# A masked-attention and feed-forward tail ordered by a tick table, with softmax denominators from TensorE

### Which function is being tuned?

```python
x = x + xattn0(...)                                   # 16 heads, 256 wide, 1024 tokens of 2 batches
x = x + experts(layernorm(x))                         # top-2 of 8 experts
# the tail, which is what the change touches:
h = layernorm(x)
q = heads(h @ Wq); k, v = heads(ctx @ Wkv)            # 16 heads of 16, 64 keys
attn = where(mask, -FMAX, q k^T * 0.25)
attn = softmax1(attn)                                 # denominator: sum(exp(a - m)) + exp(0 - m), m = max(a, 0)
x = x + (attn @ v) @ Wproj + bproj
h = layernorm(x)
hidden = h @ W1 + b1                                  # 256 -> 1024
imag = w_imag * sin(theta + 0.1 * hidden)
q = hidden + (cos(theta) * w_real + sin(theta) * w_imag) * imag * 0.1
x = x + relu(q) @ W2 + b2
```

### What does the change do?

The step loop is replaced by a table: each kind of work has a first tick, a distance and a count, and attention and feed-forward of each group have base ticks of their own. Each engine's list is sorted by tick. The attention's TensorE work takes one of two bank pairs in turn. GpSimd's two passes over the scores go: VectorE subtracts the maximum, and the weights stay undivided. The denominators come from TensorE: a matmul with ones over the turned weights (32 rows each) onto one that adds exp(-max); VectorE takes the reciprocal of 128x512 twice a group and multiplies it with the values' result, in place of ScalarE's copy. `turns` and `mixed` get eight buffers in place of four, the loads of Wproj, W1 and W2 are issued after the first gathers have landed, four tiles' gathers stand ahead of the constants on GpSimd, and the output is stored in eight pieces.

```diff
-    NBUF, FS = 8, 4
-    SB, TB, HB, YB = 0, 2, 4, 6
-    FIRST, LAST = -8, 8 * (G - 1) + 19
+    NBUF, FS, FW = 8, 8, 4
+    HB, YB = 4, 6
     b1, theta, wr, wi = (vecs[n] for n in ("L1_ffn_b1", "L1_ffn_quantum_phases", "L1_ffn_quantum_weights_real",
                                            "L1_ffn_quantum_weights_imag"))
 
-    def at(s, first, count=1):
-
-        for j in range(count):
-            g, r = divmod(s - first - j, 8)
-            if r == 0 and 0 <= g < G:
-                return [(g, j)]
-        return []
-
-    def two_at(s, first):
-
-        return [(g, 2 * i + j) for i in range(2) for g, _ in at(s, first + 2 * i) for j in range(2)]
+
+    PLAN = {
+        "gather": (-60, 29, 4), "pow2": (41, 0, 1), "pow3": (187, 0, 1), "shift": (-12, 4, 4), "badd": (62, 0, 1),
+        "b2add": (230, 0, 1), "comb": (-97, 10, 4), "agg2": (-64, 0, 1), "nb": (-54, 0, 1), "min": (-17, 4, 4),
+        "top": (-17, 5, 4), "ptd": (9, 5, 4), "div": (44, 6, 2), "addat": (72, 0, 2), "st3": (73, 1, 4), "agg3": (83, 0, 1),
+        "stage3": (91, 0, 1), "whole": (121, 13, 8), "frac": (121, 13, 8), "mix": (131, 13, 8), "add2": (255, 2, 2),
+        "stage2": (-48, 0, 1), "h2t": (-32, 0, 1), "qt": (-21, 0, 1), "exp": (-5, 9, 4), "pta": (6, 9, 4),
+        "eout": (27, 0, 1), "h3t": (109, 0, 1), "u": (120, 13, 8), "sin": (132, 13, 8), "relu": (150, 12, 8),
+        "turn2": (-26, 0, 1), "projq": (-25, 1, 2), "sc": (-16, 10, 4), "T": (29, 6, 4), "eT": (48, 0, 1), "val": (50, 6, 2),
+        "po": (71, 2, 2), "turn3": (114, 0, 1), "hid": (135, 11, 8), "sec": (182, 13, 8),
+    }
+    ATTENTION, FEED = (0, 109, 227, 345), (0, 118, 236, 344)
+    FEED_KINDS = ("hid", "u", "whole", "frac", "sin", "mix", "relu", "sec", "add2")
...
+    def tick(kind, g, i):
+        return (FEED if kind in FEED_KINDS else ATTENTION)[g] + PLAN[kind][0] + i * PLAN[kind][1]
+
+    TICKS = sorted({tick(k, g, i) for k in PLAN for g in range(G) for i in range(PLAN[k][2])})
+
+    def due(kind, s):
+        return [(g, i) for g in range(G) for i in range(PLAN[kind][2]) if tick(kind, g, i) == s]
+
+
+    USES = [(kind, g, i) for s in TICKS for kind in ("turn2", "projq", "sc", "T", "eT", "val", "po", "turn3")
+            for g, i in due(kind, s) if (kind, i) not in (("projq", 1), ("val", 0), ("po", 1))]
+    PLACE = {u: n for n, u in enumerate(USES)}
+
+    def bank(kind, g, i=0):
+        if (kind, i) == ("val", 0):
+            kind = "eT"
+        return 2 * (PLACE[(kind, g, i)] % 2)
...
+            for i in range(NBUF):
+                sp.wait_ge(gathered[i], 16)
+            sp.dma_start(bproj[:], a["L1_xattn_bproj"].partition_broadcast(P)).then_inc(p_loaded, 16)
...
-            def shift(g, j):
-                pool.wait_ge(s_top, 2 * (4 * g + j) + 2)
-                nc.gpsimd.tensor_tensor(score[:, j], score[:, j], top[:, j, :].unsqueeze(2).to_broadcast([P, HEADS, CTX]),
-                                        ALU.subtract).then_inc(shifted, 1)
-
-            def normalise(g, j):
-                pool.wait_ge(summed, 4 * g + j + 1)
-                nc.gpsimd.tensor_tensor(score[:, j], score[:, j], den[:, j, :].unsqueeze(2).to_broadcast([P, HEADS, CTX]),
-                                        ALU.mult).then_inc(normed, 1)
...
+            for n in range(4):
+                gather(n)
...
+            for j in range(4):
+                pool.wait_ge(const, 11 + j)
+                nc.gpsimd.affine_select(out=pad_map[:, :, :, :, :], in_=pad_map[:, :, :, :, :], compare_op=ALU.not_equal, fill=1.0,
+                                        base=-32 * j, pattern=[[-4, 2], [-8, 2], [-1, 4], [0, DH]],
+                                        channel_multiplier=1).then_inc(const, 1)
+            for s in TICKS:
+                for g, j in due("gather", s):
+                    if g > 0:
+                        gather(4 * g + j)
...
+            def pair_free(kind, g, i=0):
+                n = PLACE[(kind, g, i)]
+                if n < 2:
+                    return
+                kind, g, i = USES[n - 2]
+                if kind == "turn2":
+                    pe.wait_ge(out2, g + 1)
+                elif kind == "projq":
+                    pe.wait_ge(q_out, g + 1)
+                elif kind == "sc":
+                    pe.wait_ge(s_min, 4 * g + i + 1)
+                elif kind == "T":
+                    pe.wait_ge(t_act, 4 * g + i + 1)
+                    pe.wait_ge(t_dve, 4 * g + i + 1)
+                elif kind == "eT":
+                    pe.wait_ge(o_out, 2 * g + 1)
+                elif kind == "val":
+                    pe.wait_ge(o_out, 2 * g + 2)
+                elif kind == "po":
+                    pe.wait_ge(p_added, 2 * g + 2)
+                else:
+                    pe.wait_ge(out3, g + 1)
...
             def turn(g, j):
-                n = 4 * g + j
-                pe.wait_ge(normed, n + 1)
-                wait(pe, t_act, n)
-                wait(pe, t_dve, n)
-                wait(pe, out3, g)
+                pe.wait_ge(exped, 4 * g + j + 1)
+                pair_free("T", g, j)
                 for k in range(8):
-                    mm = nc.tensor.transpose(ps[:, TB + k // 4, (k % 4) * P:(k % 4) * P + P],
+                    mm = nc.tensor.transpose(ps[:, bank("T", g, j) + k // 4, (k % 4) * P:(k % 4) * P + P],
                                              score[:, j, 2 * k:2 * k + 2, :].rearrange("p h k -> p (h k)"), ident[:])
                 mm.then_inc(t_done, 1)
...
+            def turn_pad(g):
+                pe.wait_ge(e_top, 4 * g + 4)
+                pair_free("eT", g)
+                for j in range(4):
+                    mm = nc.tensor.transpose(ps[:, bank("eT", g) + 1, j * P:(j + 1) * P],
+                                             pad[:, g % 2, j, :, :].rearrange("p i h -> p (i h)"), ident[:])
+                mm.then_inc(e_turned, 1)
+
+            def values(g, m):
+                if m == 0:
+                    if g == 0:
+                        pe.wait_ge(v_ready, 2 * BATCH)
+                        pe.wait_ge(const, 15)
+                    pe.wait_ge(t_act, 4 * g + 4)
+                    pe.wait_ge(t_dve, 4 * g + 4)
+                    pe.wait_ge(e_out, g + 1)
+                else:
+                    pair_free("val", g, 1)
+                at = bank("val", g, m)
+                nc.tensor.matmul(ps[:, at, :], pad_map[:, m, :, :, :].rearrange("p r h d -> p (r h d)"), pad_t[:, :],
+                                 start=True, stop=False, skip_group_check=True)
+                for c in range(4):
+                    k = 4 * (c // 2) + 2 * m + c % 2
+                    nc.tensor.matmul(ps[32 * c:32 * c + 32, at, :], ones_bd[:, :], pt[:, k, :], start=False, stop=True,
+                                     skip_group_check=True)
+                for c in range(4):
+                    k = 4 * (c // 2) + 2 * m + c % 2
+                    mm = nc.tensor.matmul(ps[32 * c:32 * c + 32, at + 1, :], v_bd[:, g // 2, 4 * m + c, :], pt[:, k, :],
+                                          start=True, stop=True)
                 mm.then_inc(o_done, 1)
...
+                for g, j in due("exp", s):
+                    n = 4 * g + j
+                    if n == 0:
+                        act.wait_ge(const, 4)
+                    act.wait_ge(s_top, 2 * n + 2)
+                    wait(act, e_turned, g - 1)
+                    A(pad[:, g % 2, j, j, 0:HEADS], top[:, j, :], ACT.Exp, scale=-0.25).then_inc(e_top, 1)
+                    act.wait_ge(shifted, n + 1)
+                    A(score[:, j], score[:, j], ACT.Exp, scale=0.25).then_inc(exped, 1)
...
+                for g, j in due("shift", s):
+                    dve.wait_ge(s_top, 2 * (4 * g + j) + 2)
+                    V.tensor_tensor(score[:, j], score[:, j], top[:, j, :].unsqueeze(2).to_broadcast([P, HEADS, CTX]),
+                                    ALU.subtract).then_inc(shifted, 1)
...
+                for g, m in due("div", s):
+                    dve.wait_ge(o_done, 2 * g + m + 1)
+                    wait(dve, p_done, 2 * g)
+                    at = bank("val", g, m)
+                    wait(dve, o_out, 2 * g + m)
+                    V.reciprocal(rden[:, :], ps[:, at, :]).then_inc(inverse, 1)
+                    dve.wait_ge(inverse, 2 * g + m + 1)
+                    V.tensor_tensor(ot[:, m, :], ps[:, at + 1, :], rden[:, :], ALU.mult).then_inc(o_out, 1)
...
-            def total(g, j):
-                n = 4 * g + j
-                dve.wait_ge(exped, n + 1)
-                wait(dve, normed, n - 3)
-                V.tensor_reduce(den[:, j, :], score[:, j], AX.X, ALU.add).then_inc(d_step, 1)
-                dve.wait_ge(e_top, n + 1)
-                dve.wait_ge(d_step, 2 * n + 1)
-                V.tensor_tensor(den[:, j, :], den[:, j, :], etop[:, j, :], ALU.add).then_inc(d_step, 1)
-                dve.wait_ge(d_step, 2 * n + 2)
-                V.reciprocal(den[:, j, :], den[:, j, :]).then_inc(summed, 1)
...
```

(182 more changed lines are left out.)

170 lines of the change are left out of this document (38 added, 132 removed).

### Where does the old version spend its time?

One profiled execution on the slowest core, in us unless ns is written; L12 is line 12 of the kernel. 1 busy time (PEld: TensorE's weight loads), 2 busy tenths in 40 slices (PEclk: granted clock), 3 DMA queues, 4 the chain that ended last, 5 costly groups with the idle time before them and its releaser, 6 DMA issues. The chain is left out here.

```text
span 1943.6 us, 27184 instructions
## 1 busy us (share of the span) xinstructions
PE 1635.3 (84%) x9161; PEld 1070.1 (55%) x9162; DVE 987.2 (51%) x1810; ACT 770.2 (40%) x1436; POOL 502.0 (26%) x524
## 2 busy tenths in 40 slices
PE   1799999999999999999999822399999963566768
PEld 0466666666666666666666521266666642344535
DVE  4365556555655565556556552022222235567665
ACT  1355545554555455545554310122222222243444
POOL 1133333333333333333333213200000014434230
PEclk9999999999999999999999955699999985787989
DMA  4100000000000000000000181333333340001000
GB/s 154 30 1 12 12 1 12 12 12 1 12 12 12 2 11 12 12 1 12 11 4 1 33 314 43 95 108 113 112 102 108 112 137 28 11 11 33 1 11 22
DMA packets 66368, 84.80 MB, mean 44 GB/s; under 512 B 7468, under 2 KB 56536, under 8 KB 66264
## 3 DMA queue, kind: packets, MB, share of 16 engines
q1 hardware_dynamic: 63192, 75.02, 12.0%
q0 software_dynamic: 3072, 8.39, 1.3%
HBM read 66.62 MB, written 16.78 MB: 43 GB/s over the span
## 5 line engine op out<-in xcount | busy, mean ns | idle before, releaser
L590 DVE TENSOR_SCALAR_CACHE_REDUCE at_probs<-ps,at_ctx_nmx 128x1024 f32<-128x1024 f32 x256 | 318.5, 1281 | 301.6 <-PE ps L380 301.6
L357 POOL TENSOR_SCALAR at_probs<-at_probs,at_rden 128x1088 f32<-128x1088 f32 x256 | 296.7, 1172 | 164.2 <-DVE at_rden L598 164.2
L532 ACT ACTIVATE at_pt<-ps 128x512 f32<-128x512 f32 x256 | 138.9, 595 | 487.1 <-PE ps L394 487.1
L525 ACT ACTIVATE at_probs<-at_probs,at_nmx 128x1088 f32<-128x1088 f32 x256 | 306.4, 1202 | 7.2 <-DVE at_probs L590 6.8
L394 PEld LDWEIGHTS ps<-ident,at_probs 128*128 128x128 f32 x2048 | 227.1, 141 | 119.1 <-issue 66.1
L394 PE MATMUL ps<-ident,at_probs 128*128 128x128 f32 x2048 | 272.8, 276 | 2.4 <-ACT at_pt L532 2.4
L380 PE MATMUL ps<-at_k_nat,at_q_nat 64*128 64x512 f32 x1024 | 254.4, 615 | 5.8 <-issue 2.6
L415 PE MATMUL ps<-at_pt,at_v_tok 128*64 128x256 f32 x2048 | 249.1, 385 | 0.0
L604 DVE COPY at_pt<-ps 128x512 f32<-128x512 f32 x256 | 164.5, 684 | 48.5 <-PE ps L394 48.5
L415 PEld LDWEIGHTS ps<-at_pt,at_v_tok 128*64 128x64 f32 x2048 | 135.8, 136 | 95.0 <-issue 37.7
L352 POOL COPY at_probs<-at_s_ctx 128x128 f32<-128x128 f32 x128 | 37.0, 289 | 541.5 <-PE ps L400 396.0
(11 more groups left out here) (215 smaller groups left out, 1999.9 us busy)
## 6 DMA issues: line engine op xcount, KB each, us to landing
ex_b1r<-in_L_ffn_b SPq DMA_DIRECT2D x40, 512.0 KB, 3.8
ex_w<-in_L_ffn_w SPq DMA_DIRECT2D x16, 1024.0 KB, 12.8
slot_rows<-zero SPq DMA_DIRECT2D x1, 5120.0 KB, 16.6
ex_rows<-slot_rows SPq DMA_DIRECT2D x40, 128.0 KB, 2.2
ex_b2r<-in_L_ffn_b SPq DMA_DIRECT2D x40, 128.0 KB, 2.9
slot_results<-ex_y SPq DMA_DIRECT2D x40, 128.0 KB, 2.7
at_w_pair<-in_L_xattn_Wkv SPq DMA_DIRECT2D x32, 128.0 KB, 2.4
x_sb<-in_x SPq DMA_DIRECT2D x1, 2048.0 KB, 9.3
```

The lines of the kernel that those rows point to most:

```text
L357: nc.gpsimd.tensor_scalar(cols, cols, rden[:, g % SLOTS, h:h + 1], 1.0, ALU.mult, ALU.mult).then_inc(normed, 1)
L525: nc.scalar.activation(cols, cols, ACT.Exp, bias=nmx[:, s, h:h + 1], scale=-1.0, accum_out=den[:, s, h:h + 1]).then_inc(exp_done, 1)
L532: nc.scalar.activation(pt[:, (m // 2) % 2, 0, 4 * i:4 * i + 4, (m % 2) * P:(m % 2) * P + P], ps[:, TB + i, :].rearrange("p (c q) -> p c q" ...
L590: nc.vector.tensor_scalar(probs[:, s, token_cols(h)], psf[:, 1024 * h:1024 * h + TOK], -1.0, ctx_nmx[:, t // 4, c:c + 1], ALU.mult, ALU.mi ...
```

### What were the times without the change?

| | before |
|---|---|
| time, median of 3 runs | 1945.9 us (1945.09 to 1946.17) |
| profiled execution, time / span | 1945.53 us / 1943.6 us |
| TensorE busy, whole span | 1635.3 us (84%) |
| VectorE busy, whole span | 987.2 us (51%) |
| GpSimd busy, whole span | 502.0 us (26%) |
| the tail | from about 1588 us to the end |
| first and last hidden chunk of the tail begin | 1687.2 us and 1931.0 us |

### Did it help?

Run time went down by 3.8%.

The changed kernel takes 1872.24 us (median of 4 runs, 1871.71 to 1873.38), against 1945.63 us for the kernel before, measured beside it: a ratio of 0.9624, 95% interval 0.9607 to 0.9640, or 73.4 us less. The profiled execution has a span of 1870.2 us.

A forecast was written before the change was run, and what follows sets the result against it. The prediction took list order and hand-overs between engines, not one engine's work, to bound the overlapped stretch. Savings of 27 us there and 12 us in the lone attention, none at the end, sum to 39 us: 1906 us, between 1882 and 1930.

The forecast's parts named there:

- The length of a period: Overlap of attention and feed-forward: both engines 85% busy, a period about 64 us instead of 73, overlapped stretch 27 us shorter.
- The work in a period: Engines' busy time per overlapped period: VectorE stays about 50 us, TensorE gains some 4 us to about 54 us.
- GpSimd's trips: Two trips over GpSimd in each attention tile's chain: claimed to go; no separate size given.
- The bank pairs: Fixed roles of the banks in the attention's TensorE work: claimed to go; no separate size given.
- The lone attention: 99 us of one group's attention alone: some 12 us less, VectorE passing tiles consecutively, minus delays from reciprocals and GpSimd's constants.
- the end: The last 39 us, feed-forward alone: claimed to stay as it is.
- The other side: In-order lists stall at VectorE's reciprocals and TensorE's bank pairs: period some 80 us, time near 1955 us; chance of slower 0.07.

### Why the forecast had the direction and not the size

**The main cause.** The gain comes mainly from the order of the engines' lists. The changed kernel takes 1872.2 us against 1945.6; with its order alone put back to the eight-step loop it took 1936.4 us, so 64.2 of 73.4 us go. Nothing else that was put back alone cost nearly as much: with fixed bank pairs the changed kernel took 1886.1 us (13.9 us back), with four buffers in place of eight 1873.2 us, with the subtraction back on GpSimd 1870.3 us. What the order does is seen in the stretch in which one group's attention and another's feed-forward overlap: TensorE idled there for 49.7 us with the order put back, and for 10.5 us in the changed kernel.

How much the order is worth depends on the operations in it. With the old softmax operations and the bank pairs in turn, the kernel took 1922.1 us in the old order and 1893.9 us in the best of three new ones tried (which has the new buffers, constants and loads too): 28.2 us. The new operations cost 14.3 us in the old order (1922.1 to 1936.4 us, with new buffers, constants and loads beside them) and bring 21.7 us in the new one (1893.9 to 1872.2 us), or less, if better places for the old ones exist. In the old order TensorE idles about as long with either set, 49.7 and 51.2 us in the overlap, and is busy 19.2 us longer with the new one (167.8 against 148.6 us, for 72 more matmuls and at a granted clock of 0.85 against 0.89): there the added matmuls are added time. So the 73.4 us can't be cut into a share of the order and a share of the operations. The bank pairs in turn, added alone to the kernel before, gave 25.3 us.

**The length of a period (the step that failed).** The overlapped stretch consists of three periods, one for each group but the last. The forecast took TensorE's work in a period, 54 us, and let both engines be 85% busy, which made a period 64 us and the overlapped stretch 27 us shorter. The period became 52.2 us and the stretch 63.4 us shorter. Both terms were mis-sized: TensorE's work came to 48.7 us a period, and TensorE is 93% busy (146.0 of 156.5 us), VectorE 88%. With the work as measured, 85% would have given about 57 us, so the work makes some 6 us of the miss in a period and the share some 5. The 85% rested on no row. The waits of the kernel before would have carried a better figure: of TensorE's idle time in the overlap, 53.0 us were waits for VectorE to empty a bank pair, 9.0 us for ScalarE's relu and 4.4 us for normalised rows, 66.4 us together. A list in which other work stands before each of them can save nearly all of that, and here it did: TensorE's idle time in the overlap fell from 67.2 us (218.0 less 150.8) to 10.5 us (156.5 less 146.0).

**The work in a period.** The forecast left VectorE at about 50 us and raised TensorE to about 54 us. VectorE came to 45.9 us (137.76 / 3): the subtraction of whole turns went from 1173 to 692 ns (forecast 0.6 us), as forecast, but the rounding too, from 764 to 516 ns, and some of the scores' work lies ahead of the stretch now. TensorE came to 48.7 us (145.99 / 3). It did get new matmuls: 6.4 us for the ones, 6.4 us for the two wide ones and 1.8 us for turning exp(-max), which the forecast left out: 4.9 us a period where 4 were forecast. But the turned tiles' transposes went from 384 to 275 ns each, 8.0 us less over the stretch, and 16 matmuls of the scores and 15 of the second layer lie in the stretches beside it, an estimated 6 us by the busy time of those that stayed. The granted clock rose from 0.85 to 0.96; what part of the shorter matmuls it makes was not separated (with the order put back, at 0.85, a transpose took 315 ns). Transposes and rounding in the kernel before, then the rounding in the changed kernel:

```profile
L1195 PE MATMUL ps<-ident,tl_score 128*128 128x128 f32 x96 | 20.5, 384 | 32.8 <-DVE tl_pt L1465 32.4 <-POOL tl_score L1108 0.3
L1470 DVE TENSOR_SCALAR tl_whole<-tl_turns 128x512 f32<-128x512 f32 x24 | 18.3, 764 | 23.3 <-ACT tl_turns L1304 23.2
```

```profile
L1543 DVE TENSOR_SCALAR tl_whole<-tl_turns 128x512 f32<-128x512 f32 x24 | 12.4, 516 | 3.0 <-ACT tl_turns L1395 2.6
```

**GpSimd's trips.** The forecast named the two trips over GpSimd first among what goes. For the subtraction that was wrong: back on GpSimd the kernel takes 1870.3 us, no more than with it on VectorE. The product with the inverse denominator was not tried alone; with both trips back, in the best order tried for them, TensorE waited 7.3 us in the overlap for that product.

**The bank pairs.** Named second, and part of it, as above; not the larger part.

**The lone attention and the end.** 12 us were forecast for the first group, which has no feed-forward beside it, because VectorE would pass its tiles one after another; 11.2 came. That is luck: with the subtraction back on GpSimd, so that VectorE did not pass them alone, the first group gave 16.0 us, with all the old softmax operations back still 9.2 us, and with fixed bank pairs 3.1 us. Nothing was forecast for the end, and it cost 1.2 us.

**The other side.** In-order lists that stall one another with a period of 80 us did not come: the two reciprocals hold TensorE for 4.7 us in three waits over the overlap. The mechanism exists, though: with the order put back, and the bank pairs in turn, the period stayed at 72.5 us, and TensorE waited 18.3 us for VectorE to read scores out of a pair.

### What carries over to other kernels?

When two engines are each at 70% and neither is full, add up what the busier one waited for, line by line: that sum, and not a guess at a better share, is the measure of what a new order can give. Here it was 66.4 us, and 56.7 us of idle time went. In an in-order list, put work of an independent stream between two dependent steps; here that gave more than a second bank pair did. When an operation is moved to another engine together with a new order, try the move by itself: here moving the subtraction was worth nothing, while three entries of a table were worth 14.7 us with the old operations.

### What did the hardware show that was not expected?

VectorE's reciprocal grows with its columns by nearly the same amount throughout: 155 ns for 2 columns, 253 ns for 16 (both from SBUF), 3347 ns for 512 (from PSUM), which is 7.0 ns a column over the first step and 6.2 ns over the last. A multiplication of 512 columns takes 0.69 us.

An operation of VectorE with both inputs in SBUF can be held up by one of GpSimd on SBUF. In the kernel before, a subtraction that mostly takes 693 ns (the median of 32) took 2.27 us, the longest of all, when it started behind GpSimd's:

```profile
1703.17 2.01 POOL L1103 TENSOR_TENSOR tl_score<-tl_score,tl_top 128x1024 f32<-128x1024 f32 x1 [1.26 <-DVE tl_top L1414]
1703.46 2.27 DVE L1472 TENSOR_TENSOR tl_turns<-tl_turns,tl_whole 128x512 f32<-128x512 f32 x1
```

The Trainium skill, page "SBUF — State Buffer", section "Who interferes with whom", says that such an instruction contends with a GpSimd instruction that reads SBUF, and that the one that comes second is blocked to the end of the first. These two rows agree: 2.27 us is the 1.72 us to GpSimd's end and 0.55 us after it.

A stretch with more waiting also had a lower granted clock and slower matmuls. With the new order undone alone, the overlapped stretch had a granted clock of 0.85, a mean between 1.2 and 2.4 GHz, and TensorE was busy 167.8 us for 681 matmuls, 246 ns each; in the changed kernel 0.96 and 146.0 us for 649, 225 ns each. So of the 61.0 us between the two stretches 39.2 us are less waiting (49.7 us idle against 10.5) and 21.8 us less busy time, of which an estimated 7 us are the 32 matmuls that lie in the stretches beside it now (at 225 ns each). The Trainium skill, page "TensorE: Matmul & The Clock Gate", part "What's actually happening", says that the throttled clock is the default and that activity releases it; the lower grant in the stretch with more idle time agrees. Idle time alone does not give the grant: with the bank pairs in turn added alone to the kernel before, TensorE idled for 51.2 us in that stretch at 0.89.
